# A decoder layer on eight cores: the last stage in another order, and no warm-up matmuls in the scans

## The chip, the cores and the metric

One Trainium2 chip, eight cores. Each core runs the same program on its own 16 of the 128 sequences, with its own copy of the weights. The metric is the time on the device in microseconds of the slowest core. A core has five engines, each with its own instruction stream in a fixed order: TensorE (PE; its weight loads are shown as PEld), VectorE (DVE), ScalarE (ACT), GpSimd (POOL) and SyncE (SP, which issues the transfers). They meet through semaphores. TensorE's clock is granted at one of two levels, 1.2 and 2.4 GHz; the profile shows the mean of a stretch as a share of full speed.

## The reference

`x` and `ctx` are 128 sequences of 64 positions and 128 channels, in float32. Three sublayers follow each other, each added to its input and then normalised over the channels:

```
x = LN(x + mamba(x))                # projection, causal convolution, a scan with 16 states per channel, gate, projection
x = LN(x + xattn(x, ctx, mask))     # 16 heads of 8 channels, softmax over 64 keys
x = LN(x + tanh(x @ W @ W1 @ W2 + bias))
# LN(x) = (x - mean(x)) / sqrt(var(x) + 1e-5)
```

## The kernel before, in words

A core's 16 sequences are two groups (g = 0, 1) of 8 sequences, 512 rows each. A group passes through the scans in 16 steps, so there are 32 steps in all, on VectorE (`scan`, L1020) with products made by GpSimd and VectorE. While group 1 is in its scans, TensorE, ScalarE and VectorE also do group 0's attention; its last division, group 0's second normalisation and its feed-forward part come behind the last scan, among group 1's own attention and feed-forward part. What runs after the last scan is called the last stage here.

TensorE's order is written out by hand in the table `WORK` (L72 on): for each scan step a list of jobs `(name, group, bank)`. Everything behind the last scan is the list of step 33. A job first claims its bank of PSUM (`claim`): it waits until whoever used that bank before has been read out. A `sc` job takes two banks, its own and the next. PSUM has 8 banks, numbered 0 to 7. The jobs of the last stage:

- `y1`: the last sums of the scans' output; `outpa`, `outpb`: the output projection of halves a and b (row tiles 0, 1 and 2, 3) of group 1.
- `x1tra`, `x1trb`: transposes of the normalised rows; `qTa`, `qTb`: queries. ScalarE copies each to SBUF (`copy_rows`, L818).
- `sc0` to `sc3`: scores of tile i, a mask matmul (L608) and the products (L617). VectorE takes the maxima and subtracts them (`less_maxima`, L1087, L1089), ScalarE makes the exponential (`exp_probs`, L796, L799).
- `pt0` to `pt7`: transposes of the probabilities, two for each tile (L624), copied by ScalarE (`copy_probs`, L721); `pv0` to `pv3`: probabilities times values (L635). VectorE divides by the sums (`divide`, L1099, L1100).
- `atra`, `woa`, `atrb`, `wob`: transposes of the attention's output (L444) and its projection (L472). VectorE adds the residual (`add_residual`, L1065) and takes the statistics (`statistics`: `bn_stats` L1044, `bn_aggr` L1048). GpSimd raises the variance to the power -1/2 (`deviation`, L1324), and VectorE normalises (`normalise`, L1057).
- `x2tr`, `ffn` (group 0) and `x2tra`, `ffna`, `x2trb`, `ffnb` (group 1): transposes of the second normalisation's output and the feed-forward projection (L472). ScalarE makes the tanh (`tanh_ffn`, L811, L814). For group 0, GpSimd adds the residual into `f` (`add_ffn`, L1303), VectorE takes the statistics of `f`, and ScalarE writes the normalised output, with `shift` = -mean x rstd (L1242) as its bias (L931). For group 1, VectorE does the addition (L1106), the statistics and the normalisation.

Three stores follow on SP's queue in this order: group 0, group 1's half a, group 1's half b.

`KEEP_WARM` (L119) puts small matmuls whose result nobody reads (L484) ahead of some jobs. `BEGUN` starts a later job's accumulation early: ahead of `wob` and `x2trb` the bias rows (L457) of `ffna` and `ffnb` are put into their banks.

Of the kernel before, what the change touches and what calls it, by code (L numbers as in the profile page):

```python
# [6 lines left out]
def decoder_layer(nc, t, out_dram):  # L7
# [9 lines left out]
    NP = R // P  # L17
# [39 lines left out]
    def copies(pair):  # L57
# [41 lines left out]
             ("atrb", 1, 2), ("wob", 1, 6), ("x2tra", 1, 7), ("ffna", 1, 0), ("x2trb", 1, 1), ("ffnb", 1, 3)],  # L99
# [14 lines left out]
    def tiles_in(part):  # L114
# [4 lines left out]
    KEEP_WARM = {("raw0", 0): ("raw0", 0, 1), ("sc1", 0): ("pt0", 0, 3), ("pv0", 0): ("pv0", 0, 3), ("pv1", 0): ("pv1", 0, 3), ("pv2", 0): ("pv2", 0, 3),  # L119
                 ("pv3", 0): ("pv3", 0, 4), ("wob", 1): ("wob", 1, 1), ("x2trb", 1): ("x2trb", 1, 2)}  # L120
# [21 lines left out]
    with ctx:  # L142
# [3 lines left out]
        def sem(name):  # L146
            return ctx.enter_context(nc.semaphore(name))
# [51 lines left out]
        mv = sb("mv", [P, 4, NP, 2])  # L199
# [55 lines left out]
        hb_ready, x1_biased, x2_ready, f_ready = sem("hb_ready"), sem("x1_biased"), sem("x2_ready"), sem("f_ready")  # L255
        less_half, shift_ready, y_gated = sem("less_half"), sem("shift_ready"), sem("y_gated")
# [450 lines left out]
        def _(act):  # L707
# [111 lines left out]

            def query(g, part=""):  # L820
                copy_rows("qT", g, part, qT, ACT.Identity, bias=bq[:, 0:1], scale=QSCALE)
# [89 lines left out]
            query(1, "a")  # L911
            query(1, "b")
            exp_probs(1, 0)
            exp_probs(1, 1)
            copy_probs(1, 0)
            exp_probs(1, 2)
# [3 lines left out]
            copy_probs(1, 3)  # L920
            copy_rows("atr", 1, "a", attT)
            copy("x2tr", 0, x2T[:, :])
            tanh_ffn(0)
# [3 lines left out]
            copy_rows("x2tr", 1, "b", x2T)  # L927
            tanh_ffn(1, "b")
            act.wait_ge(shift_ready, 1)
            for i in range(NP):  # L930
                last = A(o[:, 0, i, :], f[:, i, :], ACT.Identity, bias=shift[:, i:i + 1], scale=rstd[:, 2, i:i + 1])  # L931
            last.then_inc(o_ready[""], 1)

        @block.vector
        def _(dve):
# [106 lines left out]
            def statistics(w, src, part=""):  # L1042
                for i in PARTS[part]:
                    last = V.bn_stats(stats[:, w, i, :], src[:, i, :])  # L1044
                step(last)
# [57 lines left out]
            def add_ffn(part):  # L1103
# [3 lines left out]
                dve.wait_ge(r3_ready, TURN[part])  # L1107
# [118 lines left out]
            divide(1, 1)  # L1226
            divide(1, 2)
            add_residual(1, "a")
            statistics(1, x1[:, 1, :, :], "a")
            divide(1, 3)  # L1230
            add_ffn_bias()
            normalise(1, x1[:, 1, :, :], x2_last, x2_ready, "a")
            add_residual(1, "b")
            statistics(1, x1[:, 1, :, :], "b")
            dve.wait_ge(r3_ready, 1)
            statistics(2, f)
            normalise(1, x1[:, 1, :, :], x2_last, x2_ready, "b")
            add_ffn("a")
            statistics(3, f1, "a")
            normalise(3, f1, o[:, 1, :, :], o_ready["a"], "a")  # L1240
            dve.wait_ge(rstd_ready[2], 1)
            V.scalar_tensor_tensor(shift[:, :], mv[:, 2, :, 0], -1.0, rstd[:, 2, :], ALU.mult, ALU.mult).then_inc(shift_ready, 1)  # L1242
# [5 lines left out]
        def _(pool):  # L1248
# [52 lines left out]
            def add_ffn(g):  # L1301
                pool.wait_ge(f_ready, 1)
                Q.tensor_tensor(f[:, :, :], x2[:, :, :], f[:, :, :], ALU.add).then_inc(r3_ready, 1)  # L1303
# [45 lines left out]
            add_bias(1)  # L1349
            deviation(1, "a")  # L1350
            add_ffn(0)
# [41 lines left out]
```

## Time and profile before

| | us |
|---|---|
| median of 2 runs | 190.65 (189.43 and 191.87) |
| the profiled execution | 189.65 |
| its span on the slowest core (core 6) | 188.0 |
| spans of the eight cores | 185.2 to 188.0 |
| busy: PE, DVE, ACT, POOL (core 6) | 138.8, 156.6, 104.7, 134.9 |

The span goes from the first to the last instruction of a core; the profiled execution's time holds 1.65 us more than it. Rows of a timeline give the start, the duration, the engine, the line of the kernel, what is written and read, and in brackets the idle time of the engine before it and what ended it. A row with x2 or more merges that many instructions.

### The profile page before, as it was taken

The numbers are of one execution on the slowest core, as the hardware profiler recorded it, in microseconds if no ns is written. First come the engines' busy times: TensorE is split into PE (matmuls) and PEld (weight loads), VectorE is DVE, ScalarE is ACT, GpSimd is POOL, SyncE is SP. The second block draws the span as 40 slices with busy tenths as digits, with TensorE's granted clock in tenths as the row PEclk, the third lists the DMA queues.
The fourth block names the chain that finished last, engine by engine and source line by source line (L and its number), as shares of the span: only waits on it lengthen the run. The fifth ranks groups of instructions, "written<-read, shape, count | busy, mean of one in ns | idle before, by whom it ended". The sixth has DMA issues, their size and how long they took to land.

```text
span 188.0 us, 3292 instructions; the slowest of 8 cores (185.2 to 188.0 us)
## 1 busy us (share of the span) xinstructions
PE 138.8 (74%) x839; PEld 62.3 (33%) x844; DVE 156.6 (83%) x256; ACT 104.7 (56%) x169; POOL 134.9 (72%) x81
## 2 busy tenths in 40 slices
PE   6999999699469296456907997786766668998530
PEld 2444343133012122122503233242442432686320
DVE  6177679989899999899799899999998678956562
ACT  2476557555488966866625657556662123782231
POOL 7864053499999999999899999999957119101431
PEclk9999999956957969996975699999999999999955
DMA  4720489899771078941599300000110000000003
GB/s 102 212 40 3 124 162 203 216 255 211 169 177 36 2 124 255 220 102 22 149 240 211 82 2 0 0 3 10 21 27 3 0 2 3 0 3 0 0 2 113
DMA packets 15872, 16.49 MB, mean 88 GB/s; under 512 B 4839, under 2 KB 9646, under 8 KB 15854
## 3 DMA queue, kind: packets, MB, share of 16 engines
q1 hardware_dynamic: 15572, 16.26, 36.5%
q8 instruction: 7, 0.11, 0.3%
q14 instruction: 11, 0.09, 0.2%
q10 hardware_dynamic: 282, 0.02, 0.1%
HBM read 6.71 MB, written 0.66 MB: 39 GB/s over the span
## 4 chain that ended last, share of the span: by engine, by line
PE 27%; DVE 22%; issue 19%; POOL 14%; DMA 6%; SPq 5%; ACT 3%; DVEq 1%; POOLq 1%; ACTq 0%
POOL dbu L1283 8%; DVE st L1020 7%; SPq L320 4%; POOL st L1291 4%; PE ps L682 3%; DMA b_rep<-bc_rows 3%; DMA u_rep<-u 3%; DVE stats L1044 3%; PE ps L624 3%; DVE st L1028 2%; PE ps L617 2%; PE ps L546 2%; PE ps L504 2%; PE ps L690 2%; DVE nmax L1087 2%
## 5 line engine op out<-in xcount | busy, mean ns | idle before, releaser
L1020 DVE TENSOR_TENSOR_SCAN st<-ps,dbu 128x512 f32<-128x512 f32 x64 | 74.7, 1209 | 3.7 <-POOL dbu L1283 2.2
L1283 POOL TENSOR_TENSOR dbu<-u_rep,b_rep 128x1024 f32<-128x1024 f32 x30 | 70.4, 2372 | 6.1 <-DMA u_rep<-u 3.6
L733 ACT ACTIVATE ps<-dt_rep,a_rep 128x504 f32<-128x504 f32 x60 | 40.5, 683 | 22.2 <-DVE st L1020 21.7
L682 PE MATMUL ps<-st,ysel 128*32 128x512 f32 (+1 forms) x130 | 28.1, 693 | 13.1 <-POOL st L1291 7.5
L1291 POOL TENSOR_TENSOR st<-st,c_rep 128x1024 f32<-128x1024 f32 x14 | 33.1, 2365 | 2.4 <-DVE st L1020 2.4
L1324 POOL TENSOR_TENSOR rstd<-var_eps,minus_half 128x2 f32<-128x2 f32 (+1 forms) x9 | 7.3, 808 | 27.6 <-DVE var_eps L1050 27.6
L1028 DVE TENSOR_TENSOR st<-st,ps 128x1024 f32<-128x1024 f32 x17 | 20.3, 1196 | 0.0
L682 PEld LDWEIGHTS ps<-st,ysel 128*32 128x32 f32 x130 | 4.6, 114 | 29.7 <-issue 29.5
L1087 DVE TENSOR_REDUCE nmax<-ps 128x16 f32<-128x1024 f32 (+1 forms) x9 | 9.8, 1093 | 1.3 <-PE ps L617 1.3
L529 PE MATMUL ps<-xTp,w_conv 128*128 128x512 f32 x16 | 9.9, 773 | 0.0
L742 ACT ACTIVATE ps<-c_rep 128x512 f32<-128x512 f32 x14 | 8.3, 589 | 1.9 <-DVE st L1028 1.3
L617 PE MATMUL ps<-k_bd,qT 64*64 64x512 f32 x64 | 9.0, 630 | 0.4 <-ACT qT L818 0.4
L1330 POOL TENSOR_TENSOR dbu<-dbu,b_rep 128x512 f32<-128x512 f32 x2 | 2.5, 1267 | 9.0 <-ACT dbu L721 9.0
L546 PE MATMUL ps<-h,w_x 128*96 128x512 f32 x8 | 5.2, 731 | 4.4 <-DVE h L981 4.4
L972 DVE SCALAR_TENSOR_TENSOR prT<-ps,vec,prT 128x488 f32<-128x488 f32 (+2 forms) x6 | 4.3, 732 | 3.6 <-ACT prT L751 3.2
L665 PE MATMUL ps<-h,skip 128*128 128x512 f32 x8 | 4.8, 689 | 3.4 <-DVE yg L1036 3.4
L624 PE MATMUL ps<-ident,pr 128*128 128x128 f32 x32 | 4.7, 279 | 3.3 <-DVE att L1100 3.3
L799 ACT ACTIVATE pr<-pr 128x1024 f32<-128x1024 f32 x4 | 4.2, 1057 | 4.7 <-DVE pr L1089 4.7
L721 ACT ACTIVATE prT<-ps 128x512 f32<-128x512 f32 x8 | 4.5, 588 | 4.2 <-PE ps L624 4.2
L444 PE MATMUL ps<-ident,x 128*128 128x128 f32 x12 | 2.5, 329 | 5.7 <-DVE x L1057 5.7
L608 PE MATMUL ps<-maskneg,identb 128*128 128x512 bf16 x16 | 5.2, 411 | 1.2 <-DVE u_rep L1089 0.9
L529 PEld LDWEIGHTS ps<-xTp,w_conv 128*128 128x128 f32 x16 | 3.8, 250 | 6.7 <-issue 6.7
(170 smaller groups left out, 262.6 us busy)
## 6 DMA issues: line engine op xcount, KB each, us to landing
dt_rep<-dt SPq DMA_DIRECT2D x16, 256.0 KB, 4.6
u_rep<-u SPq DMA_DIRECT2D x16, 256.0 KB, 5.0
c_rep<-bc_rows SPq DMA_DIRECT2D x8, 256.0 KB, 5.0
b_rep<-bc_rows SPq DMA_DIRECT2D x7, 256.0 KB, 4.7
x_in<-in_x_dram SPq DMA_DIRECT2D x2, 256.0 KB, 4.6
w_conv<-in_L_attn_conv_w_dram SPq DMA_DIRECT2D x1, 512.0 KB
ctx_in<-in_ctx_dram SPq DMA_DIRECT2D x2, 256.0 KB, 4.0
k_bd<-kT SPq DMA_DIRECT2D x32, 16.0 KB
```

What stands on the lines that cost most here:

```text
L529: last = mm(bank, w_conv[:, tap, c * P:(c + 1) * P], xTp[:, g, :, tap:tap + S], start=False, stop=tap == KC - 1)
L546: last = mm(bank[0:SSP, :], w_x[:, c, :], h[:, g, c, :], start=c == 0, stop=c == NH2 - 1)
L617: last = mm(banks[half][b * S:(b + 1) * S, :], qT[heads, (2 * c + b) * S:(2 * c + b + 1) * S], k_bd[heads, 2 * c + b, :, :], start=False, ...
L624: last = nc.tensor.transpose(bank[:, i * P:(i + 1) * P], probs(g, c // 2)[:, c % 2, i * P:(i + 1) * P], ident[:, :])
L682: last = mm(ps[j * C32:(j + 1) * C32, Y_BANK, cols], ysel[:, :], st[:, states(s), c * R + cols.start:c * R + cols.stop], start=False, stop ...
L733: A(da[:, c, :].rearrange("p (b s) -> p b s", b=NB)[:, :, 1:], src.rearrange("p (b s) -> p b s", b=NB)[:, :, 1:], ACT.Exp, scale=a_rep[:, ...
L742: A(ps[:, C_BANK, :], c_rep[:, q, :], ACT.Copy).then_inc(c_ready, 1)
L1020: V.tensor_tensor_scan(st[:, states(s), c * R:(c + 1) * R], da[:, c, :], dbu[:, s % NDB, c * R:(c + 1) * R], 0.0, ALU.mult, ALU.add).then_ ...
L1028: V.tensor_tensor(both, both, ps[:, C_BANK, :].unsqueeze(1).to_broadcast([P, 2, R]), ALU.mult).then_inc(cs_ready, 1)
L1087: V.tensor_reduce(top, src, AX.X, ALU.max, negate=True).then_inc(max_ready, 1)
L1283: Q.tensor_tensor(dbu[:, s % NDB, :].rearrange("p (c r) -> p c r", c=2), u_rep[:, first:first + 2, :], b_rep[:, q, :].unsqueeze(1).to_broa ...
L1291: Q.tensor_tensor(both, both, c_rep[:, q, :].unsqueeze(1).to_broadcast([P, 2, R]), ALU.mult).then_inc(cs_pool, 1)
```

## The change

It does five things. In step 33 of `WORK` the jobs stand in another order and on other banks: `qTa` goes ahead of `x1trb`; `sc2` gets banks 2 and 3 and `sc3` banks 4 and 5, where before they took those of `sc0` and `sc1`; `x2tr` of group 0 goes behind `sc3`, `ffn` of group 0 behind `pv1`, and `pv3` ahead of `woa`. ScalarE's order follows, with group 0's tanh ahead of the copy of half a's attention, and the first two tiles of group 0's output ahead of the tanh of group 1's half b. VectorE does its last division ahead of both residuals, and half a's normalisation behind half b's statistics; half b's normalisation stands between the two steps of the statistics of `f`, and `shift` between those of half a's last statistics. GpSimd adds group 0's feed-forward part ahead of half a's deviation, under a semaphore of its own (`f_summed`). And the warm-up matmuls of `KEEP_WARM` during the scans go: 3 ahead of each of `sc1`, `pv0`, `pv1` and `pv2`, and 4 ahead of `pv3`, all of group 0.

```diff
-        33: [("y1", 1, 3), ("outpa", 1, 4), ("outpb", 1, 5), ("atr", 0, 6), ("wo", 0, 7), ("x1tra", 1, 0), ("x1trb", 1, 2),
-             ("qTa", 1, 3), ("sc0", 1, 4), ("qTb", 1, 6), ("sc1", 1, 0), ("sc2", 1, 4), ("pt0", 1, 2), ("pt1", 1, 3),
-             ("sc3", 1, 0), ("pt2", 1, 6), ("pt3", 1, 7), ("pv0", 1, 4), ("pt4", 1, 2), ("pt5", 1, 3), ("pv1", 1, 5), ("pt6", 1, 6), ("pt7", 1, 7),
-             ("pv2", 1, 0), ("atra", 1, 1), ("x2tr", 0, 2), ("woa", 1, 4), ("pv3", 1, 3), ("ffn", 0, 5),
-             ("atrb", 1, 2), ("wob", 1, 6), ("x2tra", 1, 7), ("ffna", 1, 0), ("x2trb", 1, 1), ("ffnb", 1, 3)],
+        33: [("y1", 1, 3), ("outpa", 1, 4), ("outpb", 1, 5), ("atr", 0, 6), ("wo", 0, 7), ("x1tra", 1, 0), ("qTa", 1, 3), ("x1trb", 1, 2),
+             ("sc0", 1, 4), ("qTb", 1, 6), ("sc1", 1, 0), ("sc2", 1, 2), ("pt0", 1, 6), ("pt1", 1, 7), ("sc3", 1, 4), ("x2tr", 0, 0),
+             ("pt2", 1, 6), ("pt3", 1, 7), ("pv0", 1, 2), ("pt4", 1, 0), ("pt5", 1, 1), ("pv1", 1, 3), ("ffn", 0, 6), ("pt6", 1, 4), ("pt7", 1, 5),
+             ("pv2", 1, 0), ("atra", 1, 7), ("pv3", 1, 2), ("woa", 1, 3),
+             ("atrb", 1, 6), ("wob", 1, 4), ("x2tra", 1, 5), ("ffna", 1, 0), ("x2trb", 1, 7), ("ffnb", 1, 1)],
...
-    KEEP_WARM = {("raw0", 0): ("raw0", 0, 1), ("sc1", 0): ("pt0", 0, 3), ("pv0", 0): ("pv0", 0, 3), ("pv1", 0): ("pv1", 0, 3), ("pv2", 0): ("pv2", 0, 3),
-                 ("pv3", 0): ("pv3", 0, 4), ("wob", 1): ("wob", 1, 1), ("x2trb", 1): ("x2trb", 1, 2)}
+    KEEP_WARM = {("raw0", 0): ("raw0", 0, 1), ("wob", 1): ("wob", 1, 1), ("x2trb", 1): ("x2trb", 1, 2)}
...
+            def normalise(part):
+                for i in PARTS[part]:
+                    last = A(o[:, 0, i, :], f[:, i, :], ACT.Identity, bias=shift[:, i:i + 1], scale=rstd[:, 2, i:i + 1])
+                return last
...
             for part in "ab":
                 copy_rows("x1tr", 1, part, x1T)
-            query(1, "a")
-            query(1, "b")
+                query(1, part)
             exp_probs(1, 0)
             exp_probs(1, 1)
             copy_probs(1, 0)
+            copy("x2tr", 0, x2T[:, :])
             exp_probs(1, 2)
             copy_probs(1, 1)
             exp_probs(1, 3)
             copy_probs(1, 2)
             copy_probs(1, 3)
+            tanh_ffn(0)
             copy_rows("atr", 1, "a", attT)
-            copy("x2tr", 0, x2T[:, :])
-            tanh_ffn(0)
             copy_rows("atr", 1, "b", attT)
             copy_rows("x2tr", 1, "a", x2T)
             tanh_ffn(1, "a")
             copy_rows("x2tr", 1, "b", x2T)
+            act.wait_ge(shift_ready, 1)
+            normalise("a")
             tanh_ffn(1, "b")
-            act.wait_ge(shift_ready, 1)
-            for i in range(NP):
-                last = A(o[:, 0, i, :], f[:, i, :], ACT.Identity, bias=shift[:, i:i + 1], scale=rstd[:, 2, i:i + 1])
-            last.then_inc(o_ready[""], 1)
+            normalise("b").then_inc(o_ready[""], 1)
...
-            def statistics(w, src, part=""):
+            def statistics(w, src, part="", between=None):
                 for i in PARTS[part]:
                     last = V.bn_stats(stats[:, w, i, :], src[:, i, :])
-                step(last)
+                if between is None:
+                    step(last)
+                else:
+                    last.then_inc(dve_step, 1)
+                    count["steps"] += 1
+                    between()
+                    dve.wait_ge(dve_step, count["steps"])
...
+            def output_shift():
+                dve.wait_ge(rstd_ready[2], 1)
+                V.scalar_tensor_tensor(shift[:, :], mv[:, 2, :, 0], -1.0, rstd[:, 2, :], ALU.mult, ALU.mult).then_inc(shift_ready, 1)
...
             divide(1, 0)
             divide(1, 1)
+            add_ffn_bias()
             divide(1, 2)
+            divide(1, 3)
             add_residual(1, "a")
             statistics(1, x1[:, 1, :, :], "a")
-            divide(1, 3)
-            add_ffn_bias()
-            normalise(1, x1[:, 1, :, :], x2_last, x2_ready, "a")
             add_residual(1, "b")
             statistics(1, x1[:, 1, :, :], "b")
-            dve.wait_ge(r3_ready, 1)
-            statistics(2, f)
-            normalise(1, x1[:, 1, :, :], x2_last, x2_ready, "b")
+            normalise(1, x1[:, 1, :, :], x2_last, x2_ready, "a")
+            dve.wait_ge(f_summed, 1)
+            statistics(2, f, between=lambda: normalise(1, x1[:, 1, :, :], x2_last, x2_ready, "b"))
             add_ffn("a")
-            statistics(3, f1, "a")
+            statistics(3, f1, "a", output_shift)
             normalise(3, f1, o[:, 1, :, :], o_ready["a"], "a")
-            dve.wait_ge(rstd_ready[2], 1)
-            V.scalar_tensor_tensor(shift[:, :], mv[:, 2, :, 0], -1.0, rstd[:, 2, :], ALU.mult, ALU.mult).then_inc(shift_ready, 1)
             add_ffn("b")
...
             add_bias(1)
+            add_ffn(0)
             deviation(1, "a")
-            add_ffn(0)
             deviation(1, "b")
```

## Rows read from the trace of the kernel before

**Rows 1.** The page, part 2: TensorE's granted clock in 40 equal slices

```profile
PEclk9999999956957969996975699999999999999955
```

**Rows 2.** Windows by stage: start:end, length, busy by engine, PEclk, DMA share, GB/s

```profile
160.00:170.00 10.00, 9.81 (x148) 7.75 (x146) 6.94 (x13) 8.11 (x14) 0.41 (x1) 1.00 0.01 2
170.00:180.00 10.00, 6.74 (x62) 4.46 (x62) 7.04 (x34) 1.81 (x6) 3.70 (x4) 0.92 0.00 0
```

**Rows 3.** Windows around pauses of TensorE: PE, PEld, DVE, ACT, POOL busy, PEclk

```profile
83.00:86.20 3.20, 1.01 (x4) 0.10 (x4) 3.15 (x3) 2.95 (x6) 3.20 (x3) 1.00 0.12 21
...
93.40:96.40 3.00, 0.94 (x8) 0.03 (x1) 2.89 (x7) 1.44 (x3) 2.44 (x2) 1.00 1.03 277
116.30:119.30 3.00, 1.41 (x7) 0.21 (x6) 3.00 (x4) 1.74 (x2) 3.00 (x2) 1.00 0.00 0
137.60:140.60 3.00, 1.37 (x8) 0.78 (x9) 2.90 (x5) 1.64 (x4) 2.21 (x1) 1.00 0.16 27
```

**Rows 4.** The same window, warm-up matmuls (L484) alone: PE busy, PEld busy, PEclk

```profile
137.60:140.60 3.00, 0.74 (x3) 0.39 (x4) 1.00 0.16 27
```

**Rows 5.** Timeline of the last stage: last sum into y, query a, group 1's scores

```profile
145.59 1.02 PE L682 MATMUL ps<-st,ysel 128*32 128x256 f32 x4 [0.52 <-DVE st L1211]
...
151.71 0.38 ACT L818 ACTIVATE x1T<-ps 128x256 f32<-128x256 f32 x1 [2.13 <-PE ps L444]
...
152.74 0.65 PE L601 MATMUL ps<-x1T,wT 128*128 128x256 f32 x2
...
155.43 1.23 DVE L1087 TENSOR_REDUCE nmax<-ps 128x16 f32<-128x1024 f32 x1 [0.72 <-PE ps L617]
...
158.24 0.59 PE L608 MATMUL ps<-maskneg,identb 128*128 128x512 bf16 x2 [0.86 <-DVE u_rep L1089]
...
165.00 0.69 DVE L1089 TENSOR_TENSOR u_rep<-ps,nmax 128x512 f32<-128x512 f32 x1
```

**Rows 6.** Timeline: third exponential, pair 6/7, product 2, ffn, last division, tanh, second wo

```profile
163.00 1.06 ACT L799 ACTIVATE u_rep<-u_rep 128x1024 f32<-128x1024 f32 x1 [0.43 <-DVE u_rep L1089]
...
166.39 1.09 PE L624 MATMUL ps<-ident,u_rep 128*128 128x128 f32 x8
...
167.41 1.11 PE L635 MATMUL ps<-v_bd,dt_rep 128*64 128x18 f32 x32
...
171.18 1.16 PE L472 MATMUL ps<-w_ffn,x2T 128*128 128x128 f32 x8
...
171.99 0.26 DVE L1099 RECIPROCAL rden<-ps 128x16 f32<-128x16 f32 x1
...
173.33 0.63 ACT L811 ACTIVATE f<-f 128x512 f32<-128x512 f32 x1 [3.31 <-DVE f L1070]
...
174.38 0.68 PE L472 MATMUL ps<-wT,attT 128*128 128x128 f32 x4 [0.34 <-ACT attT L818]
```

**Rows 7.** Timeline: second residual, ffna, warm-ups, statistics, bias, half b, last addition

```profile
175.17 0.42 DVE L1065 TENSOR_TENSOR x<-ps,x 128x256 f32<-128x256 f32 x1 [1.42 <-PE ps L472]
...
175.90 0.68 PE L472 MATMUL ps<-w_ffn,x2T 128*128 128x128 f32 x4 [0.62 <-ACT x2T L818]
...
176.42 0.59 PE L484 MATMUL ps<-warm 128*128 128x512 bf16 x2
...
176.78 0.87 DVE L1044 BATCH_NORM_STATS2 stats<-f 128x6 f32<-128x128 f32 x4
...
176.95 0.69 PE L457 MATMUL ps<-ffn_rep,ones 1*128 1x256 f32 x2
...
178.38 0.60 DVE L1057 TENSOR_SCALAR b_rep<-x,mv,rstd 128x128 f32<-128x128 f32 x2
...
179.13 0.66 PE L444 MATMUL ps<-ident,b_rep 128*128 128x128 f32 x2 [1.49 <-DVE b_rep L1057]
...
180.41 1.19 PE L472 MATMUL ps<-w_ffn,x2T 128*128 128x128 f32 x4 [0.62 <-ACT x2T L818]
...
182.19 0.43 DVE L1106 TENSOR_TENSOR x<-b_rep,x 128x256 f32<-128x256 f32 x1
```

More of the change, by code:

```diff
@@ L255, in decoder_layer @@
         hb_ready, x1_biased, x2_ready, f_ready = sem("hb_ready"), sem("x1_biased"), sem("x2_ready"), sem("f_ready")
+        f_summed = sem("f_summed")
         less_half, shift_ready, y_gated = sem("less_half"), sem("shift_ready"), sem("y_gated")
@@ L1106, in add_ffn @@
                 V.tensor_tensor(f1[:, tiles, :], x2_last[:, tiles, :], f1[:, tiles, :], ALU.add).then_inc(r3_ready, 1)
-                dve.wait_ge(r3_ready, TURN[part])
+                dve.wait_ge(r3_ready, TURN[part] - 1)
+            def output_shift():
+                dve.wait_ge(rstd_ready[2], 1)
+                V.scalar_tensor_tensor(shift[:, :], mv[:, 2, :, 0], -1.0, rstd[:, 2, :], ALU.mult, ALU.mult).then_inc(shift_ready, 1)
             def attention_constants():
@@ L1302, in add_ffn @@
                 pool.wait_ge(f_ready, 1)
-                Q.tensor_tensor(f[:, :, :], x2[:, :, :], f[:, :, :], ALU.add).then_inc(r3_ready, 1)
+                Q.tensor_tensor(f[:, :, :], x2[:, :, :], f[:, :, :], ALU.add).then_inc(f_summed, 1)
             def add_bias(g):
```

## The prediction

> **What bounds the kernel now.** I read the page first, then the busy time by stage, then the timeline of the last stage engine by engine, and last the granted clock around pauses of TensorE. The clock row [rows 1] has dips to half (1.2 GHz) up to slice 22, then full clock (2.4 GHz) until the last two slices. The scans, up to about 145 us, are set by VectorE and GpSimd, and the change touches nothing on either there; on TensorE it takes warm-up matmuls away. What counts is the last stage, from group 1's scores to the store. There TensorE is busy for 9.81 of the 10 us from 160 to 170, and for 6.74 of the next ten, where the engines hand work to one another [rows 2]. The change has two questions: how much shorter is that chain, and does TensorE keep its clock?
>
> **Scores.** The first query half waits behind the second transpose. Its input is in SBUF at 151.71 + 0.38 = 152.09, yet its matmul starts at 152.74, once VectorE has delivered the other half [rows 5]. Put ahead, it starts after one hand-over, at about 152.24: 0.5 us sooner, and the first maximum starts at 154.93 instead of 155.43. The transpose that it passes loses some 0.2 us, which the gap until the second query half hides. From the first maximum to the end of the last subtraction (165.00 + 0.69) VectorE runs 10.26 us nearly without a pause [rows 5], so it now ends at 165.19.
>
> The free banks let the third score start without the 0.86 us wait shown at 158.24 [rows 5]. VectorE takes that score only after two others, so this buys nothing by itself. It gives TensorE a hole before the first transposes of probabilities; group 0's `x2tr` follows the fourth score. Gain so far: 0.5 us.
>
> **Attention.** The third exponential starts at 163.00 now [rows 6]. VectorE would release it 0.5 sooner, but ScalarE has group 0's `x2T` copy ahead of it in the new order, so I put it at 162.70 and its end at 163.76. From there I lay TensorE's jobs in the new order. A pair of transposes, or a product of probabilities and values, lets the next job begin after 1.02 (166.39 to 167.41) and a product lasts 1.11 [rows 6]. `ffn` lasts 1.16 [rows 6] and lets the next begin after about 1.0, as the 0.68 of `ffna` at 175.90 did after 0.52 [rows 7]. With 0.19 for a hand-over, pair 4/5 starts at 163.95, product 1 at 164.97, group 0's `ffn` at 165.99, pair 6/7 at 166.99, product 2 at 168.01, the first half's transpose at 169.03, product 3 at 169.27, ending at 170.38. The last exponential is done at about 166.0, so `ffn` ahead of pair 6/7 delays that pair by some 0.9 us, to behind its 166.39 of before. Still, product 3 no longer stands behind `x2tr` and the first `wo` half; the last division starts at 170.49 instead of 171.99 [rows 6].
>
> After it the gain grows. Before, the second `wo` started 174.38 - 171.99 = 2.39 us after that division. In these lay group 0's tanh on ScalarE (173.33, 0.63 long [rows 6]), behind which the second half of the attention waited for its copy. In the new order the tanh is long over; I take 0.5 of its 0.63 as the gain. So the second `wo` starts at 170.49 + 1.89 = 172.38 and ends 0.68 later [rows 6], at 173.06, and VectorE adds it at 173.17 instead of 175.17 [rows 7]. **At this point the chain is 2.0 us ahead.**
>
> **The end.** It is spent again by the order behind it. From that addition to the statistics of `f` VectorE took 176.78 - 175.17 = 1.61 us [rows 7], so it is free at 174.78. Only now does it normalise half a (0.60, as the row at 178.38 [rows 7]), until 175.38. Before, that step stood ahead of the second residual, and half a's projection ran beside the residual's statistics. Now TensorE has everything for both halves in series: transpose a, `ffna`, two warm-up matmuls, the begun bias of half b, transpose b, `ffnb`. Half b's input is normalised at about 176.85 (0.87 of statistics and 0.60 after 175.38 [rows 7]), so it is TensorE that is late, and the warm-ups and the bias, which before lay beside VectorE's statistics, now lie on the path.
>
> The price depends on the clock. Between the end of the second `wo` (173.06) and transpose a (175.5) TensorE does nothing, and in the microsecond before it little. Before, a pause from 177.64 (176.95 + 0.69) to 179.13 [rows 7] ended at half clock (the last two slices of [rows 1]). I take half clock from about 175 to the end. At that level the rows give 0.66 for a transpose of a half and 1.19 for its projection; from the one's end to the other's start 180.41 - 179.79 = 0.62, and from `ffnb`'s end (181.60) to VectorE's addition at 182.19 another 0.59 [rows 7]. Warm-ups and bias start 0.53 apart at full clock (176.42, 176.95 [rows 7]); at half clock I bound each by 0.85 and 1.06, and take 0.9. Sum from 175.38: 0.15 hand-over + 0.66 + 0.62 + 1.0 (`ffna`, less its drain) + 0.9 + 0.9 + 0.66 + 0.62 + 1.19 + 0.59 = 7.29, so the addition of `ffnb` starts at 182.67. Before it was 182.19. What follows it is unchanged, and ends the kernel. **The last stage: +0.5 us**, with bounds of +0.4 and +0.8 from the two values.
>
> Edits that cost nothing here: the output shift now stands between statistics and their aggregation, where VectorE waits for GpSimd's power, out at about 178.7; half a's addition does not start before 178.6 at half clock, so the wait is covered. At full clock the cover is about gone, and 0.1 us shows. ScalarE's wait for the shift now stands ahead of half b's tanh, for which VectorE's last addition waits; the shift is there at about 179.7, the copy of transpose b not before 180.3, so it holds nothing. The two outputs of group 0 in front of that tanh end before `ffnb` does. GpSimd's order only follows its inputs. No transfer is moved; the store of group 0 is still first of the three in SP's queue, and ready sooner.
>
> **No warm-ups in the scans.** Sixteen small matmuls go. Their time is worth nothing: VectorE sets the pace. What they hold up is the clock. From 137.6 to 140.6 TensorE is busy for 1.37 us [rows 3], of which 0.74 are warm-ups [rows 4]; 0.63 us is left. In the nearest stretches before a fall it did more: 1.01 us in 83.0 to 86.2, 0.94 in 93.4 to 96.4, and after both the clock went to half [rows 1, 3]; with 1.41 in 116.3 to 119.3 it held [rows 3]. So I expect a fall near 141. Next come product 3 of group 0 and earlier sums into y, which have slack: the last scans are still running. What has none is y's last sum, 1.02 us at 145.59 [rows 5], for which all else waits. By the ratio of `ffnb` at half to `ffna` at full clock, 1.19 to 0.68 [rows 7], it costs 0.77 more if the clock is not back. It costs nothing if the work from 140.6 on has brought it back. Bounds 0 and 0.77; I take 0.3, nearer to nothing, since at half clock those jobs fill TensorE almost without a pause.
>
> **Sum.** 189.65 us (the profiled execution: span 188.0 and 1.65 around it) + 0.5 + 0.3 = 190.45; I say 190.4. The two runs shown are 189.43 and 191.87, the median 190.65: the profiled one lies 1.0 below it, and the runs differ by more than the change.
>
> **Rivals.**
> *The clock holds at the end* (17 in 100). If half b's work stays at 2.4 GHz, TensorE's series is about 5 us and VectorE is the bound: from the statistics of `f` to the last addition it took 182.19 - 176.78 = 5.41 before [rows 7]; with 0.3 for the shift's wait and the order, 175.38 + 5.7 = 181.1, a gain of 1.1, and 188.55 us in all with nothing lost in the scans. For it: full clock for 0.92 of 170 to 180 at a busy share of 2 in 3 [rows 2]. Against it: the pause of 2.4 us comes before the transposes now, not between them.
>
> *The clock does not come back after 141* (8 in 100), slower. The place is the stretch from y's last sum to the first scores, where TensorE's jobs are short and wait for others. The price at half clock: 0.77 for the sum, 0.5 each for the projection of half a and the query (as 1.19 to 0.68), 0.28 for a transpose (0.66 to an estimated 0.38), 0.8 for the first score (as a product, 1.11 at full): 2.85 us, so 193.0; another 0.9 if two more scores fall behind VectorE by their masks (0.59 each at full [rows 5]), 193.9. It decides if TensorE is still at half clock at 148. The Trainium skill (TensorE: Matmul & The Clock Gate, What's actually happening) says that the low clock is the default and that activity lifts it; by it the loose work here would leave the clock down, and the time would be that of this rival. The rows agree so far that loose work did not lift it: it was at full in 116.3 to 119.3 [rows 3] because it had been full before.
>
> *The forecast* (65 in 100): half clock at the end, little lost in the scans, 190.0 to 191.2. The remaining 10 in 100 are steps mis-sized either way.
>
> **Range.** 188.2 to 192.4: it takes in the first rival, the 0.77 and the spread of the runs, and leaves out the second rival and the tails. About 2% (3.8 us) is what a measurement here can tell from no change. No case reaches that on the fast side, so 0.06 for errors of the sum; slower 0.07, the second rival at its upper price; within 2%: 0.87.
>
> **What would show it.** Right: the first maximum 0.5 us sooner against y's end, the addition of the second `wo` 2.0 us sooner, and the last addition no sooner than before; a granted clock of 0.50 in `ffna` and `ffnb`; a dip of the clock near 141. Wrong: full clock in `ffna` (first rival), half clock after 148 (second), or pair 6/7 ahead of 166.39, in which case `ffn` cost nothing and my chain in attention is too long.

## The result: 0.5% slower, and the profile after

| | before | after |
|---|---|---|
| median, us | 189.96 (42 runs) | 191.74 (43 runs) |
| ratio after / before | | 1.0054, 95% interval 1.0029 to 1.0080 |
| profiled execution, its longest span | 189.65, 188.0 (core 6) | 192.36, 190.8 (core 3) |

By the ratio, which leaves out the slow executions (17 of the 43 of after, at 193.27 to 196.32), the change costs about a microsecond; the medians, 1.8 us apart, take them in. The profiled executions stand 2.8 us apart in span; 0.84 of it is that the scans happened to end at 146.61 on the core of after and at 145.77 on that of before (from core to core that moment differs by 2.8 us in the profile of before and by 3.8 in that of after). From there to the last instruction it is 44.20 us after and 42.20 before: 2.0 us come from behind the scans. So every step below is counted from the end of VectorE's last product of the scans (L1211 before, L1224 after) on the core itself, and the steps behind the last sum into y from that sum's end.

The page's clock row and the windows of core 3, the slowest (start:end, length, busy PE, PEld, DVE, ACT, POOL, granted clock, DMA share, GB/s):

```profile
PEclk9978999999657969996965799999985999999555
```

```profile
137.00:140.00 3.00, 1.39 (x11) 1.11 (x10) 2.90 (x5) 1.89 (x3) 2.27 (x2) 1.00 0.12 22
140.00:143.00 3.00, 2.71 (x40) 2.06 (x44) 2.41 (x3) 2.25 (x4) 1.39 (x2) 0.77 0.11 25
143.00:146.00 3.00, 2.60 (x14) 0.31 (x6) 2.79 (x4) 0.04 (x1) 2.81 (x2) 0.50 0.00 0
146.00:149.00 3.00, 2.32 (x8) 0.57 (x5) 1.65 (x6) 0.00 (x0) 0.00 (x0) 0.59 0.00 0
...
160.00:170.00 10.00, 9.66 (x134) 7.49 (x130) 8.19 (x13) 7.57 (x14) 2.12 (x3) 1.00 0.01 3
170.00:180.00 10.00, 6.56 (x82) 4.90 (x79) 5.95 (x32) 2.16 (x5) 3.29 (x4) 0.79 0.00 0
```

Where [rows 1] had nines, there is a dip in slices 30 and 31 now: half clock from the second half of 140 to 143 until about 148. The end is at half clock for three slices instead of two, and 170 to 180 has 0.79 where [rows 2] had 0.92.

The timeline of after, core 3, through y's last sum and the first scores:

```profile
144.73 3.58 PE L682 MATMUL ps<-st,ysel 128*32 128x512 f32 x10 [0.40 <-POOL st L1301]
...
145.86 0.75 DVE L1224 TENSOR_TENSOR st<-st,ps 128x256 f32<-128x256 f32 x2
...
148.43 0.76 DVE L1039 TENSOR_TENSOR yg<-ps,sg 128x256 f32<-128x256 f32 x2 [1.25 <-PE ps L682]
...
156.65 1.22 DVE L1096 TENSOR_REDUCE nmax<-ps 128x16 f32<-128x1024 f32 x1 [0.24 <-PE ps L617]
...
167.71 1.16 PE L472 MATMUL ps<-w_ffn,x2T 128*128 128x128 f32 x8
...
168.70 1.04 PE L624 MATMUL ps<-ident,u_rep 128*128 128x128 f32 x8
...
172.38 0.26 DVE L1108 RECIPROCAL rden<-ps 128x16 f32<-128x16 f32 x1 [0.76 <-PE ps L635]
```

The scans end at 145.86 + 0.75 = 146.61. TensorE's last ten sums into y run in one piece at half clock until 148.31, 1.70 behind that, and VectorE waits 1.25 us for them; before, the last sum ended 0.84 behind the scans ([rows 5]: 146.61 against 145.77). There the same ten sums came in two pieces, six in 1.14 us and the last four in 1.02, with 0.52 idle between them:

```profile
143.92 1.14 PE L682 MATMUL ps<-st,ysel 128*32 128x512 f32 x6 [1.21 <-POOL st L1291]
```

Cores 0 to 5 of after have 1.69 or 1.70. Cores 6 and 7 have 0.84, without the warm-ups too: there the granted clock did not fall (1.00 in every window of 3 us from 137 to 149 on core 6). Then the first maximum starts 8.34 behind y's end (before 8.82) and the last division 24.07 (before 25.38).

And the end of the same core:

```profile
174.36 0.71 PE L472 MATMUL ps<-wT,attT 128*128 128x128 f32 x4
...
175.18 0.42 DVE L1074 TENSOR_TENSOR x<-ps,x 128x256 f32<-128x256 f32 x1 [0.56 <-PE ps L472]
...
176.79 0.60 DVE L1066 TENSOR_SCALAR b_rep<-x,mv,rstd 128x128 f32<-128x128 f32 x2
...
177.54 0.66 PE L444 MATMUL ps<-ident,b_rep 128*128 128x128 f32 x2 [2.47 <-DVE b_rep L1066]
178.09 0.59 DVE L1066 TENSOR_SCALAR b_rep<-x,mv,rstd 128x128 f32<-128x128 f32 x2
...
178.82 1.20 PE L472 MATMUL ps<-w_ffn,x2T 128*128 128x128 f32 x4 [0.63 <-ACT x2T L818]
...
179.81 1.06 PE L484 MATMUL ps<-warm 128*128 128x512 bf16 x2
...
180.80 1.22 PE L457 MATMUL ps<-ffn_rep,ones 1*128 1x256 f32 x2
...
181.95 0.69 PE L444 MATMUL ps<-ident,b_rep 128*128 128x128 f32 x2
...
183.26 1.20 PE L472 MATMUL ps<-w_ffn,x2T 128*128 128x128 f32 x4 [0.62 <-ACT x2T L818]
...
185.04 0.42 DVE L1115 TENSOR_TENSOR x<-b_rep,x 128x256 f32<-128x256 f32 x1 [1.22 <-ACT x L814]
```

VectorE has half b normalised at 178.68, but its transpose starts at 181.95, when TensorE is through with half a's projection, the warm-ups and the begun bias. From the second residual to the last addition it takes 9.86 us, where [rows 7] have 182.19 - 175.17 = 7.02.

### The profile page after: what moved, and what is told of

It is laid out like the page before. It is cut to its first block, busy times and chain, and to the rows that moved or that the text cites. A ratio compares the mean times of both kernels' runs of the same rounds, so it can differ in the third digit from the quotient of the medians.

```text
span 190.8 us, 3260 instructions; the slowest of 8 cores (186.7 to 190.8 us)
## 1 busy us (share of the span) xinstructions
PE 138.1 (72%) x828; PEld 61.2 (32%) x828; DVE 156.1 (82%) x256; ACT 104.5 (55%) x169; POOL 134.8 (71%) x81
## 4 chain that ended last, share of the span: by engine, by line
POOL 26%; PE 24%; issue 17%; DVE 13%; DMA 10%; SPq 5%; ACT 1%; POOLq 1%; DVEq 1%; ACTq 0%
POOL dbu L1293 16%; POOL st L1301 9%; DMA u_rep<-u 6%; DVE st L1023 5%; DMA x_in<-in_x_dram 5%; SPq L320 4%; PE ps L682 3%; PE ps L535 3%; PE ps L624 2%; PE ps L635 2%; PE ps L472 2%; PE ps L444 2%; POOL u L1309 2%; DVE nmax L1096 2%; PE ps L617 2%
## 5 line engine op out<-in xcount | busy, mean ns | idle before, releaser
L682 PE MATMUL ps<-st,ysel 128*32 128x512 f32 (+1 forms) x130 | 31.7, 750 | 14.7 <-POOL st L1301 9.7
L546 PE MATMUL ps<-h,w_x 128*96 128x512 f32 x8 | 5.9, 846 | 3.4 <-DVE h L984 3.4
L1313 POOL TENSOR_TENSOR f<-x,f 128x512 f32<-128x512 f32 x1 | 1.3, 1267 | 9.0 <-ACT f L811 9.0
L529 PE MATMUL ps<-xTp,w_conv 128*128 128x512 f32 x16 | 7.4, 604 | 0.0
L635 PE MATMUL ps<-v_bd,prT 128*64 128x18 f32 x128 | 5.1, 218 | 2.1 <-ACT prT L721 2.1
```

The lines of the kernel that those rows point to most:

```text
L635: last = mm(bank[b * S:(b + 1) * S, pair * 2 * VW:(pair + 1) * 2 * VW], src[:, (pair % 4) * P + b * S:(pair % 4) * P + (b + 1) * S], v_bd[ ...
L682: last = mm(ps[j * C32:(j + 1) * C32, Y_BANK, cols], ysel[:, :], st[:, states(s), c * R + cols.start:c * R + cols.stop], start=False, stop ...
```

## The experiments

In e1 to e7 some or all cores were granted 0.81 of full speed for long stretches, the kernel before beside them too, so their times say little and their steps are read from cores at 1.00. This table is worked out from each core's timeline: y's end and the last instruction behind the scans' end, the others behind y's end, in us.

```
kernel, core               y's end  1st max  last div  2nd resid  last add  last instr
before, all eight to 0.1     0.84     8.82     25.38     28.56      35.58     42.20
after, cores 0 to 4          1.70     8.34     24.07     26.86      36.72     44.20
after, core 6                0.84     8.34     24.07     26.87      36.30     42.90
e1, core 6                   1.70     8.87     25.46     28.64      35.57     43.01
e3, core 0                   1.70     8.34     24.07     26.86      34.67     42.13
e3, core 1                   0.83     8.34     24.07     26.87      34.67     41.29
e4, core 3                   1.70     8.34     24.06     26.86      35.87     43.34
e5, core 1                   1.70     8.34     24.07     26.87      35.72     43.21
e5, core 0                   1.70     8.34     24.07     26.87      34.71     42.19
e5, core 6                   1.57    12.04     27.77     30.56      39.16     46.51
e7, core 1                   1.70     8.34     23.13     26.98      36.02     43.49
e8, core 1 (others alike)    0.84     8.34     24.06     26.86      34.67     41.27
e9, core 3                   0.84     8.33     24.06     26.86      33.88     40.40
e9, core 0                   0.84     9.75     25.51     28.31      35.33     41.58
e10, core 4                  0.84     8.34     24.07     26.87      33.55     39.79
e11, cores 1 and 3           1.70     8.34     24.07     26.86      36.72     44.20
```

Theory 1: the dropped warm-ups held the clock, and y's last sum pays. Theory 2: at the end, both halves' work in series at half clock, with warm-ups and bias in it, pays. Against them: the new order itself is longer, or the clock has nothing to do with it.

**e1, the kernel before without the scans' warm-ups.**

```diff
-    KEEP_WARM = {("raw0", 0): ("raw0", 0, 1), ("sc1", 0): ("pt0", 0, 3), ("pv0", 0): ("pv0", 0, 3), ("pv1", 0): ("pv1", 0, 3), ("pv2", 0): ("pv2", 0, 3),
-                 ("pv3", 0): ("pv3", 0, 4), ("wob", 1): ("wob", 1, 1), ("x2trb", 1): ("x2trb", 1, 2)}
+    KEEP_WARM = {("raw0", 0): ("raw0", 0, 1), ("wob", 1): ("wob", 1, 1), ("x2trb", 1): ("x2trb", 1, 2)}
```

> The kernel before, with the sixteen warm-up matmuls of the scans taken out and nothing else changed. Measure: from the end of VectorE's last product of the scans to y's last sum (0.84 us in the kernel before, 1.70 on six of eight cores of the changed one) and to the last instruction (42.20 before, 44.20 changed). Theory 1: the warm-ups alone hold the clock over the pauses around 138 to 141 us; without them it is at half from about 141 until past y's last sum, which then takes 1.70; the rest is as before, so 43.06 from the scans' end to the end, and about 0.5% slower. Rival: the dip comes from the new order of the last stage, or the warm-ups cost nothing: 0.84 and 42.20.

Ratio 1.0067, 1.0038 to 1.0097. Windows of its core 6:

```profile
139.00:142.00 3.00, 2.67 (x24) 0.93 (x24) 2.31 (x4) 1.23 (x3) 2.58 (x2) 0.50 0.10 19
142.00:145.00 3.00, 3.00 (x10) 0.73 (x10) 2.16 (x5) 0.00 (x0) 0.99 (x1) 0.50 0.00 0
145.00:148.00 3.00, 2.09 (x14) 1.38 (x12) 1.54 (x8) 0.13 (x1) 0.00 (x0) 0.93 0.00 0
```

In the old order, too, the clock falls and y's sum ends at 1.70; everything behind keeps its place, and the end is 0.81 later. On core 7 it stayed down much longer (windows of core 7):

```profile
142.00:145.00 3.00, 2.22 (x8) 0.60 (x9) 2.79 (x6) 0.00 (x0) 1.86 (x2) 0.50 0.00 0
145.00:148.00 3.00, 2.32 (x8) 1.22 (x7) 0.98 (x3) 0.00 (x0) 0.00 (x0) 0.50 0.00 0
148.00:151.00 3.00, 2.16 (x11) 1.79 (x10) 2.16 (x14) 0.60 (x1) 0.97 (x2) 0.50 0.00 0
151.00:154.00 3.00, 2.80 (x13) 2.43 (x13) 2.01 (x7) 0.60 (x2) 0.43 (x1) 0.50 0.01 3
154.00:157.00 3.00, 2.61 (x14) 1.16 (x15) 1.38 (x11) 0.64 (x2) 1.28 (x2) 0.96 0.00 0
```

Its scans end at 144.66, the first maximum is at 10.41 behind y and the last instruction at 44.57: the second rival of the prediction, on one core.

**e2, the changed kernel with the four warm-ups ahead of `pv3` put back.**

```diff
-    KEEP_WARM = {("raw0", 0): ("raw0", 0, 1), ("wob", 1): ("wob", 1, 1), ("x2trb", 1): ("x2trb", 1, 2)}
+    KEEP_WARM = {("raw0", 0): ("raw0", 0, 1), ("pv3", 0): ("pv3", 0, 4), ("wob", 1): ("wob", 1, 1), ("x2trb", 1): ("x2trb", 1, 2)}
```

> The changed kernel with only the four warm-ups ahead of group 0's last product (pv3) put back. Theory 1: those four alone keep the clock; y's last sum is back at 0.84 on all cores, the rest of the last stage is as in the changed kernel (42.50 from y's end), 43.34 from the scans' end, 0.86 us less than 44.20. Rival: the fall comes from all the missing warm-ups together, so that four do not hold it: 1.70 and 44.20.

Ratio 1.0079, 1.0049 to 1.0110: no gain, a miss. No core was at 1.00 in its profile, so its time settles nothing. Its steps do say something: at 0.81 y's sum ends at 1.03 on all eight cores, with no fall to half, while of the six cores of e1 at 0.81 five fell and had 1.44 to 1.70; the sixth, which fell and rose again earlier, had 1.03. It did not hold for long everywhere: on cores 0, 6 and 7 of e2 the clock fell to half some 7 us behind the scans, and the first maximum came at 9.91 to 9.99 instead of 8.82.

**e3, the changed kernel with the end's pause filled:** ten warm-ups ahead of `x2tra`, between the second `wo` and transpose a.

```diff
-    KEEP_WARM = {("raw0", 0): ("raw0", 0, 1), ("wob", 1): ("wob", 1, 1), ("x2trb", 1): ("x2trb", 1, 2)}
+    KEEP_WARM = {("raw0", 0): ("raw0", 0, 1), ("wob", 1): ("wob", 1, 1), ("x2tra", 1): ("x2tra", 1, 10), ("x2trb", 1): ("x2trb", 1, 2)}
```

> The changed kernel with ten warm-up matmuls more, ahead of the transpose of half a (x2tra), where TensorE waits 2.5 us for VectorE. Theory 2: the end is dear because TensorE runs half a's and half b's projections in series at half clock. With the pause filled the clock stays at full through ffna; ffna takes 0.68 instead of 1.20, the two warm-ups and the bias ahead of x2trb start 0.53 apart instead of 1.0, and the last addition comes 1.3 to 1.9 us sooner than the changed kernel's 36.72 after y's end: 34.8 to 35.4. Rival: the order is what costs (VectorE's late half a), the clock does not: 36.7 as before, or later if the ten stand in the way.

Ratio 1.0084, 1.0053 to 1.0115, on that chip no faster than the others; on cores 0, 1 and 2, at 1.00, the last addition is at 34.67, 34.67 and 34.83, some 2.0 sooner than after. Core 0's timeline, TensorE:

```profile
174.00 2.32 PE L484 MATMUL ps<-warm 128*128 128x512 bf16 x10
176.63 0.41 PE L444 MATMUL ps<-ident,b_rep 128*128 128x128 f32 x2 [0.31 <-DVE b_rep L1066]
177.66 0.68 PE L472 MATMUL ps<-w_ffn,x2T 128*128 128x128 f32 x4 [0.62 <-ACT x2T L818]
178.18 0.59 PE L484 MATMUL ps<-warm 128*128 128x512 bf16 x2
178.71 0.69 PE L457 MATMUL ps<-ffn_rep,ones 1*128 1x256 f32 x2
179.33 0.44 PE L444 MATMUL ps<-ident,b_rep 128*128 128x128 f32 x2
180.40 0.68 PE L472 MATMUL ps<-w_ffn,x2T 128*128 128x128 f32 x4 [0.62 <-ACT x2T L818]
```

The same jobs at full clock: from the start of transpose a to that of `ffnb` 3.77 us, where after took 183.26 - 177.54 = 5.72.

**e4, no warm-ups ahead of `x2trb`**, and **e5, half a normalised ahead of half b's statistics**, each an edit of the changed kernel by itself:

```diff
-    KEEP_WARM = {("raw0", 0): ("raw0", 0, 1), ("wob", 1): ("wob", 1, 1), ("x2trb", 1): ("x2trb", 1, 2)}
+    KEEP_WARM = {("raw0", 0): ("raw0", 0, 1), ("wob", 1): ("wob", 1, 1)}
```

```diff
             add_residual(1, "b")
-            statistics(1, x1[:, 1, :, :], "b")
             normalise(1, x1[:, 1, :, :], x2_last, x2_ready, "a")
+            statistics(1, x1[:, 1, :, :], "b")
```

> The changed kernel without the two warm-ups ahead of x2trb. Theory 2: they stand in TensorE's series, 0.99 us at half clock (179.81 to 180.80), and VectorE waits 1.22 us for the end of that series, so the last addition comes 1.0 us sooner: 35.7 after y's end. Rival: they lie beside other work, as in the kernel before: no change, 36.7.

> The changed kernel with VectorE's normalisation of half a moved back by one step: ahead of the statistics of half b, behind its residual. Nothing else. Theory 2: TensorE's series of both halves begins with that normalisation and sets the last addition; it starts 1.1 us sooner (the statistics it passes), so the last addition comes 1.1 us sooner, 35.6 after y's end against 36.72, on a core at full clock until the pause. The second residual stays at 26.9. Rival: VectorE's own work is the bound and its order does not matter: 36.7.

Ratios 1.0086 (1.0057 to 1.0114) and 1.0136 (1.0015 to 1.0257). By the steps, e4 takes 0.85 and e5 1.00 off the last addition, with the clock's fall at 29.1 behind the scans in both, as in after. So each piece of the series is paid nearly in full (1.0 and 1.1 were expected): the two warm-ups, and the delay of half a's input. On cores 0 and 4 of e5 the fall came at 32.5, and the last addition another 1.0 sooner.

**e7, group 0's `ffn` behind `atrb`** instead of ahead of pair 6/7 (in `WORK`; ScalarE's tanh, VectorE's bias and GpSimd's addition of group 0 follow):

```diff
-             ("pt2", 1, 6), ("pt3", 1, 7), ("pv0", 1, 2), ("pt4", 1, 0), ("pt5", 1, 1), ("pv1", 1, 3), ("ffn", 0, 6), ("pt6", 1, 4), ("pt7", 1, 5),
+             ("pt2", 1, 6), ("pt3", 1, 7), ("pv0", 1, 2), ("pt4", 1, 0), ("pt5", 1, 1), ("pv1", 1, 3), ("pt6", 1, 4), ("pt7", 1, 5),
...
-             ("atrb", 1, 6), ("wob", 1, 4), ("x2tra", 1, 5), ("ffna", 1, 0), ("x2trb", 1, 7), ("ffnb", 1, 1)],
+             ("atrb", 1, 6), ("ffn", 0, 2), ("wob", 1, 4), ("x2tra", 1, 5), ("ffna", 1, 0), ("x2trb", 1, 7), ("ffnb", 1, 1)],
```

> The changed kernel with group 0's ffn on TensorE moved from ahead of pair 6/7 to behind the second half's transpose of the attention, and its bias and tanh moved behind it. This tests my step that ffn delays pair 6/7 by some 0.9 us. If so: the last division 1.0 us sooner (23.1 after y's end against 24.07), the second residual 0.4 to 0.9 sooner (26.0 to 26.5 against 26.86; ffn now stands ahead of the second wo, partly in a hole of 0.9). Rival: pair 6/7 waits for the exponential anyway: 24.0.

Ratio 1.0117, 1.0047 to 1.0187. The last division is at 23.13, 0.94 sooner as expected, but the second residual is at 26.98, 0.1 later, a miss. Core 3, TensorE and ScalarE:

```profile
171.49 1.13 PE L472 MATMUL ps<-w_ffn,x2T 128*128 128x128 f32 x8
171.66 0.38 ACT L818 ACTIVATE attT<-ps 128x256 f32<-128x256 f32 x1 [2.05 <-PE ps L444]
173.39 0.52 PEld L472 LDWEIGHTS ps<-wT,attT 128*128 128x128 f32 x4 [0.33 <-issue]
```

The copy that the second `wo` needs is done at 172.04; `ffn`, the warm-up and the bias hold `wo` until 173.39. The microsecond of `ffn` has moved from one side of the division to the other. The last addition came at 36.02 although the residual was no sooner, because the clock fell at 32.7 behind the scans instead of 29.2; on core 0 of e11, the changed kernel with its fall at 32.5, the addition is at 36.03 too.

**e8, the changed kernel held in both places, with no job moved:** the warm-ups of e2 and of e3 together.

```diff
-    KEEP_WARM = {("raw0", 0): ("raw0", 0, 1), ("wob", 1): ("wob", 1, 1), ("x2trb", 1): ("x2trb", 1, 2)}
+    KEEP_WARM = {("raw0", 0): ("raw0", 0, 1), ("pv3", 0): ("pv3", 0, 4), ("wob", 1): ("wob", 1, 1), ("x2tra", 1): ("x2tra", 1, 10), ("x2trb", 1): ("x2trb", 1, 2)}
```

> The changed kernel with both dips of the clock held: the four warm-ups ahead of pv3 put back, and ten ahead of x2tra as in e3; its order is untouched. Theories 1 and 2 together: y's last sum 0.84, the last addition 34.7 after y's end as in e3, 41.3 from the scans' end to the end on cores at full clock, against 44.2 for the changed kernel and 42.2 for the kernel before: the new order alone is worth 0.9 us, and the clock turned it into a loss. Rival: without the other twelve warm-ups the clock falls elsewhere, 42.2 or more.

**e6, e9 and e10, held and reordered.** e6 and e10 are one kernel, the changed one with all sixteen scan warm-ups back, six warm-ups and half b's begun bias ahead of `x2tra`, none ahead of `x2trb`, half a's normalisation as in e5, and at the end the work for half b ahead of what nobody waits for:

```diff
-    KEEP_WARM = {("raw0", 0): ("raw0", 0, 1), ("wob", 1): ("wob", 1, 1), ("x2trb", 1): ("x2trb", 1, 2)}
+    KEEP_WARM = {("raw0", 0): ("raw0", 0, 1), ("sc1", 0): ("pt0", 0, 3), ("pv0", 0): ("pv0", 0, 3), ("pv1", 0): ("pv1", 0, 3), ("pv2", 0): ("pv2", 0, 3),
+                 ("pv3", 0): ("pv3", 0, 4), ("wob", 1): ("wob", 1, 1), ("x2tra", 1): ("x2tra", 1, 6)}
...
-    BEGUN = {("pt6", 0): ((1, "outpa"), (1, "outpb")), ("wob", 1): ((1, "ffna"),), ("x2trb", 1): ((1, "ffnb"),)}
+    BEGUN = {("pt6", 0): ((1, "outpa"), (1, "outpb")), ("wob", 1): ((1, "ffna"),), ("x2tra", 1): ((1, "ffnb"),)}
...
+            tanh_ffn(1, "b")
             act.wait_ge(shift_ready, 1)
             normalise("a")
-            tanh_ffn(1, "b")
...
             statistics(3, f1, "a", output_shift)
-            normalise(3, f1, o[:, 1, :, :], o_ready["a"], "a")
             add_ffn("b")
             statistics(3, f1, "b")
+            normalise(3, f1, o[:, 1, :, :], o_ready["a"], "a")
             normalise(3, f1, o[:, 1, :, :], o_ready["b"], "b")
```

The edit of e5 is in both. In e9 the entry `("x2tra", 1)` of `KEEP_WARM` is left out, so that its pause stays empty but for the begun bias. e11 is the changed kernel without an edit, beside e10.

> e6 without its six warm-ups in the pause ahead of x2tra. If the clock were the whole price of the end, the last addition would fall back by 2 us, from 33.2 in e6 to about 35. If the order is the other part, TensorE's series is now short (no warm-ups and no bias between the halves, half a early), and half clock costs only its transposes and projections: 34.0 to 34.5 after y's end, 40.3 to 40.8 from the scans' end to the end.

> A version meant to beat both: the changed kernel with all warm-ups of the scans put back, six warm-ups and the begun bias of half b in the pause ahead of x2tra, none ahead of x2trb, half a's normalisation ahead of half b's statistics, half b's last statistics ahead of half a's output, and half b's tanh ahead of group 0's output. If theories 1 and 2 hold: y's last sum 0.84 on all cores, full clock through ffnb, the last addition about 33.5 after y's end (36.72 changed, 35.58 before), and 40.0 from the scans' end to the end against 42.20 before, so about 1% faster than before. Rival: something else holds the end (group 0's outputs on ScalarE, the three stores): 41 to 42.

> The version that holds the clock through the scans and through the end's pause, with norm a ahead of group 1's statistics and the end's vector work reordered, once more, now for its time beside the kernel before. Theory (the warm-ups that the change dropped, and the series of half a and half b at half clock, are what the change lost): y's last sum ends 0.84 us behind the scans on all cores, group 1's last addition 33.2 to 33.7 behind y, the last instruction 39.4 to 40.1 behind the scans where the kernel before has 42.2, so 2.1 to 2.8 us, a ratio of 1.011 to 1.015. Rival (the end is bound by something that the order and the clock don't move): the last instruction 41 or more behind the scans, a ratio under 1.007.

> The changed kernel itself, unedited, on the same chip as the held and reordered version. Theory: y's last sum 1.70 us behind the scans on most cores, group 1's last addition 36.2 to 36.7 behind y, the last instruction 43.7 to 44.2 behind the scans, a ratio of 0.989 to 0.996 against the kernel before, so about 4 us behind the other version of this call. Rival (the missing warm-ups cost nothing on a core where the clock holds by itself): y's last sum 0.84 behind the scans on most cores, the last instruction 42.9 to 43.3.

In the last two the expected ratios are before over this; those measured here are this over before.

| | this, us | before, us | ratio |
|---|---|---|---|
| e8 | 188.94 | 189.70 | 0.9931 (0.9890 to 0.9971) |
| e9 | 188.29 | 189.70 | 0.9953 (0.9913 to 0.9994) |
| e6 | 192.72 | 192.93 | none given |
| e10 | 187.79 | 190.72 | 0.9900 (0.9845 to 0.9954) |
| e11, the changed kernel again | 191.41 | 190.72 | 1.0021 (0.9975 to 1.0067) |

In e8 all eight cores have y's end at 0.84 and the last addition at 34.66 to 34.76: with the clock held in both places, and not a job moved, the changed kernel is faster than the one before. Core 1's windows, against the dip of after:

```profile
140.00:143.00 3.00, 2.77 (x44) 1.29 (x42) 2.42 (x3) 2.26 (x4) 1.55 (x1) 1.00 0.09 19
143.00:146.00 3.00, 1.50 (x8) 0.46 (x9) 2.79 (x6) 0.00 (x0) 2.04 (x2) 1.00 0.00 0
```

e11 repeats the result in its steps: y's end at 1.63 to 1.70 on all eight cores, the last instruction at 43.5 to 44.2. Its ratio alone, 1.0021, would not tell it from the kernel before, and before over this, 0.998, lies outside the expected 0.989 to 0.996. e10 beside it is the fastest, 39.4 to 40.2 on its cores; before over this is 1.010, just short of the expected 1.011. The four cores of e6 that were at 1.00 agree, with 39.4 to 40.1. The core 4 of e10, TensorE at the end:

```profile
173.71 0.69 PE L458 MATMUL ps<-ffn_rep,ones 1*128 1x256 f32 x2
174.34 0.44 PE L445 MATMUL ps<-ident,b_rep 128*128 128x128 f32 x2
175.40 0.68 PE L473 MATMUL ps<-w_ffn,x2T 128*128 128x128 f32 x4 [0.62 <-ACT x2T L819]
176.55 0.41 PE L445 MATMUL ps<-ident,b_rep 128*128 128x128 f32 x2 [0.47 <-DVE b_rep L1067]
177.59 1.10 PE L473 MATMUL ps<-w_ffn,x2T 128*128 128x128 f32 x4 [0.63 <-ACT x2T L819]
```

Transpose b now waits 0.47 for VectorE: the series on TensorE is no longer the bound. The clock falls only within `ffnb` on this core. Between e9 and e10 lies only the filled pause: 0.2 to 0.7 us on the last addition, core 0 of e9 left out. So in this order half clock costs little: on the other seven cores of e9 it fell at 29.1 to 31.5 behind the scans, and the last addition is still at 33.88 to 33.96, a little sooner than the expected 34.0 to 34.5. On core 0 of e9, with all sixteen warm-ups of the scans, the clock fell at 6.5 behind the scans, and the first maximum came 1.4 late.

## Why the prediction was right and wrong

The time, 191.74, lies within 188.2 to 192.4 and within 2%, but 190.4 was too low; the range held because it was wide. Its sum was 0.8 us above the profiled execution of before, yet 190.4 stands below the 190.65 of the two runs shown, so as a time it forecast no loss; the stretch behind the scans grew by 2.0. Both signs of the terms were right, and two terms were mis-sized.

- *Scores, 0.5 us sooner:* right. First maximum at 8.34 behind y, predicted 154.93 - 146.61 = 8.32, before 8.82.
- *Attention:* right but for 0.2. Predicted from y's end: `ffn` 19.38, pair 6/7 20.38, last division 23.88; measured 19.40, 20.39, 24.07. That `ffn` ahead of pair 6/7 costs about 0.9 is shown by e7 (0.94).
- *The second residual 2.0 sooner:* 1.70. Besides the 0.2 above, the second `wo` started 174.36 - 172.38 = 1.98 us behind the last division instead of 1.89: of the 0.5 taken for the tanh, 0.4 came.
- *The end, 7.29 us from half a's normalisation to the last addition:* the series and the half clock are right (e3, e4, e5), the size is not: 185.04 - 177.39 = 7.65 (176.79 + 0.60 is 177.39). Hand-over 0.15, transposes 0.66 and 0.69, the waits for ScalarE 0.62, `ffna`'s 0.99 and `ffnb`'s 1.20 came as taken. The failed term is "0.9 + 0.9" for warm-ups and bias: 180.80 - 179.81 = 0.99 and 181.95 - 180.80 = 1.15, the bias above its upper bound of 1.06. The 0.53 that was scaled for both is the way from the warm-ups to the bias; from the bias to the next job it is 0.62 at full clock (179.33 - 178.71 in e3). So 0.36 is missing here and 0.30 from the step before (1.70 for 2.0): the last addition is 1.14 later than before, where +0.5 was forecast.
- *The scans' warm-ups, "I take 0.3, nearer to nothing":* this step failed. The fall near 141 came as forecast, but the work after it did not bring the clock back in time: it came back 1.8 us behind the scans' end, when y's sum was over. Not only the last sums but those ahead of them ran late and ended in them: 1.70 for 0.84. The 0.86 is above the upper bound of 0.77, which scaled the last four sums alone, by 1.19 to 0.68; all ten took 3.58 us for 1.14 + 1.02, and the 0.52 idle between them was used up. e1 shows the price in the old order, e8 its absence with four of the sixteen warm-ups back.
- *Rival, the clock holds at the end:* it did not, in after. e3 and e8 made it hold, and its estimate (181.1, so 34.5 behind y) was met with 34.67. It was a correct price for a condition that the order alone doesn't give.
- *Rival, the clock does not come back:* not in the profile of after, but it exists. On core 7 of e1 it is worth 1.6 us on the first maximum. On cores 6 and 7 of e5 and core 3 of e3 the clock came back only 13.5 to 13.8 us behind the scans; the first maximum was at 12.03 or 12.04 there, 3.7 late, where the rival's terms behind y are 2.08 or, with two scores more, 2.98. The Trainium skill (TensorE: Matmul & The Clock Gate, What's actually happening) has the low clock as the default that activity lifts; after's dip, which ended at 148.4 when ten sums had run in one piece for 3.58 us, agrees with it, and so do the two cores of e1: TensorE was busy for all of 142 to 145 on core 6, where the clock came back next, and for 2.22 us on core 7, where it did not.

With the clock held the new order gains 42.20 - 41.27 = 0.93 us: e8 differs from before by the order, by ten warm-ups more at the end and by twelve fewer in the scans, with y's end at 0.84 in both. The change gave that away: 0.86 to y's last sum and 2.05 to the clock at the end (36.72 against 34.67), which leaves the 2.0 us lost. The 2.05 is the price of half clock for the series as it stands there; in e9, with a shorter series, half clock costs 0.2 to 0.7. The kernel before with its own pause filled was not run, so that the 0.93 is the order's alone is argued and not shown. For it speaks that in before VectorE came to the last addition, at 182.19, without idle time, just as the tanh ended (181.70 + 0.38 = 182.08), so that a faster `ffnb` by itself would have left VectorE's series as it was:

```profile
181.70 0.38 ACT L814 ACTIVATE x<-ps 128x256 f32<-128x256 f32 x1 [1.44 <-PE ps L472]
182.03 0.16 DVE L1242 SCALAR_TENSOR_TENSOR shift<-mv,rstd 128x4 f32<-128x4 f32 x1
```

Left open is what decides on which cores the clock falls and comes back; and whether warm-ups other than the four ahead of `pv3` matter was not tried.

## What to carry to other kernels

A few matmuls whose result nobody reads can hold the clock for a job that comes several microseconds later (four of them in e8, on all eight cores): price their removal at the first job on the path behind the pause that they filled, with the whole run of jobs up to that one at half clock. When work is moved ahead, look at where the pause goes that it leaves behind; here it went to the place where TensorE becomes the bound, and filling it with ten small matmuls was worth 2.05 us, where the order with the clock held was worth 0.93. A shorter series there is the other way: e9, with its end reordered and its pause unfilled, has the last addition 2.84 sooner than after. Warm-ups belong in a pause, where they cost nothing (behind the ten of e3 TensorE still waited 0.31 us for VectorE); the two that stood behind `ffna` cost 0.85 us.

## What the runs showed of the hardware

- Begun bias rows, with one row of weights, take as long a place as real work: 1.22 us for two at half clock and 1.15 to the next job, beside 1.20 for the four matmuls of `ffna`.
- With the same instructions, the clock's fall at the end came at 29.1 to 29.3 or at 32.1 to 32.5 behind the scans, from core to core (e11, and cores 0, 1, 4 and 5 of e5), which is worth 0.5 to 1.0 us on the last addition.
- Besides half and full there was a granted clock of 0.81, as on core 3 of e2 (windows):

```profile
140.00:143.00 3.00, 2.62 (x41) 1.32 (x40) 2.21 (x3) 1.58 (x3) 2.33 (x2) 0.81 0.13 28
143.00:146.00 3.00, 2.37 (x10) 0.65 (x10) 2.51 (x6) 0.00 (x0) 1.26 (x2) 0.81 0.00 0
```

The Trainium skill (TensorE: Matmul & The Clock Gate, Seeing it yourself) states a limit of 13/16 for a whole die once three of its cores run dense matmuls. The level agrees with 0.81; that it takes the whole die does not, as in e5 cores 2 and 3 were at 0.81 in the last stage and cores 0 and 1 of the same die at 1.00. What set it no run here shows: the chip that had it in e5 to e7 did not in e10 and e11.
